# Last stage: the normalised rows made by ScalarE, in the turn of their own batch

### What does this kernel compute?

```python
def _layernorm(x, axis=-1, eps=1e-05):
    m = jnp.mean(x, axis=axis, keepdims=True)
    v = jnp.var(x, axis=axis, keepdims=True)
    return (x - m) / jnp.sqrt(v + eps)
...
    x = x + _L0_xattn_ref(ctx_2048, _layernorm(x, axis=-1), L0_xattn_b, itok_Bx1_68_817)
    x = x + _L0_ffn_ref(_layernorm(x, axis=-1), ...)          # attention and 8 experts, top 2
    # last stage:
    x = x + _L1_xattn_ref(_layernorm(x, axis=-1), ctx_2048, mask_BxS2_if0, ...)
    x = x + _L1_ffn_ref(_layernorm(x, axis=-1), ...)
...
def _L1_xattn_ref(embeds, patch_embeds, patch_lens, W_in, b_in, g_res, g_init):
    h = rmsnorm(embeds, g_res)                                # mean square + 1e-5
    h = jnp.einsum('bld,ed->ble', h, W_in) + b_in
    h_patch = rmsnorm(patch_embeds, g_init)
    return _hnet_depool(h, h_patch, patch_lens)               # rows of a scan, picked by a patch matrix, + h
def _L1_ffn_ref(x, kernel, input_scale, kernel_scale, bias):  # fp8 quantised x @ kernel + bias
```

### What was edited?

The normalised rows `xh` are computed by ScalarE as `res * factor + shift`, where `shift = -mean * factor`; before, VectorE subtracted the mean and multiplied by the factor. GpSimd makes the negated mean and the offset, in two operations of its own beside the two for the factor. ScalarE makes `xh` of batch t in turn t, between `qv` and `mt`; VectorE made it at the start of turn t+1.

```diff
-        HD = Steps(sem("h_dve"), "xh x3")
+        HD = Steps(sem("h_dve"), "x3")
+        HX = Steps(sem("h_act_rows"), "xh")
...
-        HP = Steps(sem("s_pool"), "vv r12")
+        HP = Steps(sem("s_pool"), "vv negmean r12 shift")
...
                     passed(pool, SD, "aggr", t, 0)
                     pool.tensor_scalar(rh[:, 0, :], mvh[:, :, 1], 1.0 + EPS, EPS * EPS, ALU.mult, ALU.add).then_inc(HP.sem, 1)
+                    pool.tensor_scalar(negmean[:], mvh[:, :, 0], -1.0, None, ALU.mult).then_inc(HP.sem, 1)
                     passed(pool, HP, "vv", t, 0)
-                    passed(pool, HD, "xh", t, 1)
+                    passed(pool, HX, "xh", t, 1)
                     pool.tensor_tensor(rh[:, 1, :], rh[:, 0, :], halfneg[:], ALU.pow).then_inc(HP.sem, 1)
+                    passed(pool, HP, "r12", t, 0)
+                    pool.tensor_tensor(shift[:], negmean[:], rh[:, 1, :], ALU.mult).then_inc(HP.sem, 1)
                 if t.on(-1):
                     gather(t, -1, 1)
...
                 if t.on(0):
+                    passed(act, HP, "shift", t, 0)
+                    passed(act, HE, "t", t, 0, 1)
+                    for tt in range(QT):
+                        last = act.activation(xh[:, tt, :].unsqueeze(1), res[:, bass.ds(t.b(0) * QT + tt, 1), :], ACT.Identity,
+                                              scale=rh[:, 1, tt:tt + 1], bias=shift[:, tt:tt + 1])
+                    last.then_inc(HX.sem, 1)
                     passed(act, AE, "mt", t, 0)
...
-                if h:
-                    tok = [res[:, bass.ds(t.b(1) * QT + tt, 1), :] for tt in range(QT)]
-                    passed(v, HP, "r12", t, 1)
-                    passed(v, HE, "t", t, 1, 1)
-                    for tt in range(QT):
-                        last = v.tensor_scalar(xh[:, tt, :].unsqueeze(1), tok[tt], mvh[:, tt, 0:1], rh[:, 1, tt:tt + 1], ALU.subtract, ALU.mult)
-                    last.then_inc(HD.sem, 1)
...
                     passed(v, SD, "stats", t, 0)
-                    passed(v, HD, "xh", t, 1)
+                    passed(v, HX, "xh", t, 1)
...
-                    passed(pe, HD, "xh", t, 1)
+                    passed(pe, HX, "xh", t, 1)
```

More of the change, by code:

```diff
@@ L1493, in last_phase @@
         sth, mvh, rh = sb("sth", [P, QT, 6]), sb("mvh", [P, QT, 2]), sb("rh", [P, 2, QT])
+        negmean, shift = sb("negmean", [P, QT]), sb("shift_c", [P, QT])
         xh, nt = sb("xh_c", [P, QT, D]), sb("nt", [P, KD, S])
```

### What did one profiled run look like?

One profiled execution on the slowest core, in us unless ns is written; L12 is line 12 of the kernel. 1 busy time (PEld: TensorE's weight loads), 2 busy tenths in 40 slices (PEclk: granted clock), 3 DMA queues, 4 the chain that ended last, 5 costly groups with the idle time before them and its releaser, 6 DMA issues. The chain is left out here.

```text
span 1626.9 us, 40347 instructions
## 1 busy us (share of the span) xinstructions
PE 1389.1 (85%) x12384; PEld 919.4 (57%) x12385; DVE 1090.3 (67%) x2886; ACT 721.7 (44%) x1429; POOL 524.8 (32%) x653
## 2 busy tenths in 40 slices
PE   1799989998999889998898719999999999957775
PEld 1244545454554445454455318888888888845554
DVE  4566787777777878778864246566674555548886
ACT  1355556554555556555552214343434444412332
POOL 4212233323423243332321124444440000046662
PEclk9678899989899999999997559999999999977887
DMA  2200010110011010110000053333321111133331
GB/s 79 87 12 27 21 40 21 39 32 26 19 39 39 20 38 19 39 39 19 20 14 14 14 163 111 97 93 106 109 85 45 45 45 45 34 96 95 116 114 58
DMA packets 64492, 88.41 MB, mean 54 GB/s; under 512 B 7587, under 2 KB 52019, under 8 KB 64438
## 3 DMA queue, kind: packets, MB, share of 16 engines
q1 hardware_dynamic: 42566, 44.95, 9.0%
q0 software_dynamic: 10176, 31.47, 6.5%
q10 hardware_dynamic: 11696, 11.27, 2.0%
HBM read 56.70 MB, written 30.97 MB: 54 GB/s over the span
## 5 line engine op out<-in xcount | busy, mean ns | idle before, releaser
L439 ACT ACTIVATE prob<-s 128x512 f32<-128x512 f32 (+1 forms) x512 | 273.0, 545 | 255.5 <-PE s L884 144.2
L578 DVE TENSOR_REDUCE negm_x<-s 128x2 f32<-128x512 f32 x256 | 170.9, 681 | 68.8 <-PE s L854 67.8
L1397 DVE CAST hid_h<-hf 128x256 bf16<-128x256 f32 x312 | 104.2, 336 | 155.9 <-ACT hf L1332 153.9
L578 DVE TENSOR_REDUCE negm_c<-s 128x2 f32<-128x256 f32 (+1 forms) x256 | 138.3, 550 | 86.0 <-PE s L856 84.1
L1454 PE MATMUL hb<-nx_h,w_h 128*128 128x256 bf16 x624 | 171.6, 275 | 8.3 <-ACT hf L1332 5.4
L1332 ACT ACTIVATE hf<-hb,b 128x256 f32<-128x256 f32 x312 | 135.3, 474 | 95.6 <-PE hb L1454 76.1
L1469 PE MATMUL yb<-w_h,hid_h 128*128 x624 | 170.0, 272 | 8.0 <-DVE hid_l L1400 7.3
L1454 PE MATMUL hb<-nx_l,w_h 128*128 128x256 bf16 x624 | 171.3, 274 | 0.0
L1454 PE MATMUL hb<-nx_h,w_l 128*128 128x256 bf16 x624 | 171.2, 274 | 0.0
L1469 PE MATMUL yb<-w_h,hid_l 128*128 x624 | 170.0, 272 | 0.0
L1469 PE MATMUL yb<-w_l,hid_h 128*128 x624 | 170.0, 272 | 0.0
(11 more groups left out here) (289 smaller groups left out, 2963.1 us busy)
## 6 DMA issues: line engine op xcount, KB each, us to landing
wf<-in_fc POOLq DMA_DIRECT2D x28, 512.0 KB, 4.3
xt<-xs SPq DMA_DIRECT2D x39, 256.0 KB, 2.7
ys<-yt ACTq DMA_DIRECT2D x39, 256.0 KB, 2.2
ctxb<-in_ctx SPq DMA_DIRECT2D x16, 512.0 KB, 3.7
res<-in_x SPq DMA_DIRECT2D x16, 256.0 KB
u_d<-uo SPq DMA_DIRECT2D x16, 256.0 KB, 2.3
u<-u_d SPq DMA_DIRECT2D x16, 256.0 KB, 2.8
out<-out_t SPq DMA_DIRECT2D x16, 256.0 KB, 2.5
```

The costliest lines, as they stand in the source:

```text
L439: act.activation(prob[:, n % NPT, :, lo:S], s2[n % 2][:, :, lo:S], ACT.Exp).then_inc(p_full, 1)
L578: v.tensor_reduce(negm[k][:, qq, h0:h0 + 3:2], s1[n % 2][:, :, 0:keys], AX.X, ALU.max, negate=True).then_inc(s1_free, 1)
L1397: v.tensor_copy(hid[0][:, f, :], hf[:, f % NH, :]).then_inc(s_hi, 1)
```

### How fast was the old version?

| | before |
|---|---|
| time, median of 3 runs | 1621.61 us (1612.25 to 1627.3) |
| profiled execution: its own time, span | 1628.61 us, 1626.9 us |
| busy in the span: TensorE, VectorE | 1389.1 us (85%), 1090.3 us (67%) |
| busy in the span: ScalarE, GpSimd | 721.7 us (44%), 524.8 us (32%) |
| last stage, first gather to the end of the span | about 1431 to 1627 us |

### What did the forecast say?

The prediction took the closed chain through GpSimd's factor and gathers to bound the last stage, not VectorE; two added operations cost about 0.65 us a turn, 15 x 0.65 = 9.8 us, giving 1631 us, 0.6% slower (range 1620 to 1642 us).

### Did it help?

New time over old: 1.0093, so slower.

| | before | after |
|---|---|---|
| time, median of 6 runs | 1618.53 us (1612.06 to 1628.61) | 1639.7 us (1626.81 to 1645.11) |
| ratio to before | 1 | 1.0093, 95% interval 1.0054 to 1.0131 |
| profiled execution: its own time, span | 1628.61 us, 1626.9 us | 1640.35 us, 1638.7 us |
| last stage in the profile, first gather to the end of the span | 1431.3 to 1626.9: 195.6 us | 1428.8 to 1638.7: 209.9 us |
| one turn of the hardware loop, mean of 11 | 10.73 us | 11.72 us |

The kernel is 0.9% slower. The profiles place it: the last stage is 14.3 us longer, while in these two executions everything ahead of it took 2.5 us less. Of the 14.3 us, 11 x 0.99 = 10.9 us lie in the turns of the hardware loop, 2.5 us in the four turns written out ahead of it (40.87 to 43.41 us, from the end of the first batch's second add), and 1.0 us in the drain behind the last add (28.2 to 29.2 us).

A forecast was written before the change was run, and what follows sets the result against it.

The forecast's parts named there:

- What bounds the turn: Last stage: closed chain from second add through GpSimd's factor and gathers sets the turn; VectorE idles 0.93 us for gathered rows.
- Nothing gained from the freed VectorE: Last stage: taking the normalised rows, 0.80 us a turn, off VectorE only lengthens its 0.93 us idle stretch.
- The slack: Last stage: VectorE has about 0.9 + 0.8 us to absorb ScalarE's matrix copy and later activations coming about 1 us later.
- The price of the two operations: GpSimd before second gathers: negated mean 0.15 us, offset 0.19 + 0.23 us, issue 0.1 us; about 0.65 us a turn.
- The number of turns: Last stage: 15 turns pass through the chain, each about 0.65 us longer, 9.8 us in all.
- The way to the other side: Last stage: gathers issue faster while VectorE is quiet, some 0.5 us a turn back, about 1621 us; no separate chance given.
- The drain: End of the last stage, after the last gather: stays about as it was.

### Why was the prediction right in direction and short in size?

**Main cause.** The change puts two small GpSimd operations into the closed chain that sets the turn of the last stage: second add, first pair of gathers, factor, second pair of gathers, landing, second add. With these two operations alone added to the kernel before, the rows still made by VectorE, the turn of the loop rose from 10.73 to 11.62 us and the last stage by 12.2 us, of 14.3 us for the whole change (ratio 1.0057, interval 1.0017 to 1.0096). With the rows on ScalarE and without the two operations (the offset held at zero, so that the mean is not subtracted), the ratio was 0.9982 (0.9945 to 1.0020). With the same two operations behind the second pair of gathers it was 0.9978 (0.9940 to 1.0016). It is their place, not their work and not the move of the rows, that costs.

**What bounds the turn.** The prediction said that the chain through GpSimd sets the turn and VectorE does not. The chain of waits after the change still runs that way, the second add waits for the gathered rows in every turn of the loop, and these three runs bear it out. The other direction is not symmetrical. With the rows on ScalarE and no operation added, the last gather started 0.55 us sooner behind the factor and the turn was only 0.11 us shorter; with VectorE's rounding constant put into PSUM in the kernel before, 0.47 us sooner and the turn no shorter. In both the rows came later behind their gather: from the start of the last gather to the start of the second add it was 3.51 and 3.54 us, where it was 3.07 us before. In the slowest of these turns (4.36 us) SyncE's loads of `u` and `plug` were issued within 0.6 us of that gather, but no run moves them alone, so why the rows came later is open. VectorE's own work, with the wait for `y`, ended last in two of the 11 turns with the rows on ScalarE, and in none with the constant in PSUM.

**Nothing gained from the freed VectorE.** Right as to the time. Wrong as to where the 0.80 us goes: it was to lengthen VectorE's wait for the gathered rows. That wait shrank, from 8.0 us in 9 times to 5.6 us in 10, and the wait for ScalarE's `y` grew from 1.7 us in 3 times to 14.6 us in 10 (over 9.3 and 9.4 turns). The normalised rows took ScalarE 1.09 us (forecast 0.84), and that its later results are wanted only in the next turn is no slack for `y`: VectorE wants it early there, ahead of the second add. TensorE has a part in the longest waits: in the three turns with a wait of 1.9 us, the product that `y` is made from took 1.03 us in place of 0.61 us; over the 11 turns TensorE's mean granted clock was 0.79 of full speed, where it was 0.85 before. The slack was just enough; in five turns about 0.3 us were left of it.

**The price of the two operations, the term that was mis-sized.** The prediction took 0.65 us a turn, 15 times, 9.8 us. The loop's turn grew by 0.99 us: 0.87 us from the factor's first operation to the last gather, 0.12 us behind it. Piece by piece: the power starts 0.10 us later after the first operation of the factor (forecast 0.15); from the power's end to the gather it is 0.86 us in place of 0.19, so +0.67 (forecast 0.52, with 0.1 us for the issue, for which no row stood; it took 0.29 us more); the power itself is 0.53 us longer and the first gather 0.42 us shorter (forecast: no change in either). 0.10 + 0.67 + 0.53 - 0.42 = 0.88 us. That the forecast came so near is in part luck, since the two pieces that it did not see largely cancel. The bare price was nearly right: with VectorE's rounding constant in PSUM, where GpSimd's operations ran at their free lengths, the chains of the two kernels differ by 3.60 - 2.98 = 0.62 us. The missing part is that GpSimd stands still behind VectorE: 3.45 - 2.98 = 0.47 us a turn before, all of it on the first gather, and 4.32 - 3.60 = 0.72 us after, 0.53 us on the power and 0.19 us on the negated mean. The prediction priced the power by a row in which it had just slipped in ahead of VectorE's addition; the negated mean pushes it 0.1 us later, 0.02 us behind the start of that addition.

The Trainium skill states this under "Who interferes with whom" in "SBUF — State Buffer": a VectorE instruction with two SBUF inputs contends with a GpSimd instruction that reads SBUF, and whichever starts first holds what they share for the whole instruction. For the GpSimd instruction that starts second the traces agree: 1.25 us for the power that started 0.02 us behind such an addition, 0.72 us for the one that started 0.09 us ahead of it, and 0.19 us for an offset that started amid an addition with one input in PSUM, against 0.74 us for one that started 0.01 us into one with both in SBUF. That GpSimd holds VectorE for the whole instruction when it starts first they do not show: the addition that started 0.09 us into the power of 0.72 us took 0.69 us, as it did with one input in PSUM. The same section has a VectorE addition of this kind leave a DMA issued by GpSimd alone, since making its descriptors needs only the write side (inferred there). Here the two differ: the indirect gather took 1.50 us where it started 0.11 us behind `qq` with two SBUF inputs and 1.04 to 1.08 us with one, and the measurement decides.

**The number of turns.** 15 passes was right, but they are not alike. The 11 turns of the hardware loop gave 10.9 us. In the first two written-out turns VectorE has nothing to round and the turn grew by 0.4 and 0.2 us; all four together gave 2.5 us.

**The way to the other side.** The prediction's rival was that the gathers issue faster once VectorE no longer makes the rows, which would give 0.5 us a turn back. The first gather did get 0.42 us shorter. But it did so too with the rows still on VectorE and only the two operations added (1.16 us): it starts later, past the end of VectorE's `qq`. And what it gave back the power took. With the rows moved and no operation added the gather took 1.04 us too: it started 0.02 us behind `qq` there and not 0.11 us. In two written-out turns of the kernel before, with the rows on VectorE, it starts and lasts just so, so it is the moment of its start and not the quiet on VectorE; and the turn gained only 0.11 us.

**The sum.** 1631 us was forecast, 0.6% slower; the median is 1639.7 us, and the ratio says 0.9% (0.5% to 1.3%). The drain was to stay as it was; it took 1.0 us more, and over the eight kernels it lies between 28.2 and 29.8 us. What is left open: 2.1 us of the last stage appear only with both parts of the change together (209.9 us against 207.8 us). Half of them lie in the turns of the loop, where the rows came later behind the last gather (3.18 us against 3.00 us); no run shows why.

### What carries over to other kernels?

Follow the closed chain that sets the period of a loop and look at what a change adds between two of its links, not at which engine gets relief: 0.80 us taken from an engine beside the chain gave nothing, and two operations of 0.2 us on it cost 0.9 us a turn; behind the gathers the same two cost nothing that the times show. Small GpSimd operations cost what the wait, the issue and VectorE's neighbour make of them, so price them from several rows, and ask for each whether it will start ahead of or behind a VectorE addition of two SBUF tiles. Where one stretch of a chain is shortened, look whether the next one keeps its length: half a microsecond a turn taken out ahead of the last gather here bought a tenth or nothing, since the gathered rows then came later.

### What did the runs show of the hardware that was not expected?

- A GpSimd operation on 128 x 2 elements that started 0.01 to 0.02 us behind a VectorE addition of two SBUF tiles (0.69 us) was about 0.53 us longer: the offset took 0.74 us in place of 0.20 us, the power 1.25 us in place of 0.72 us. An indirect gather that started 0.11 us behind such an addition took 1.50 us in place of 1.04 us. With one of the addition's inputs in PSUM all of them ran at their short times.
- The gather is not held at every start behind such an addition: where it started 0.02 us behind `qq` it took 1.04 us, and `qq` took 0.75 us in place of 0.69 us.
- The negated mean took 0.42 us behind VectorE's `qb` with input and output in SBUF, and 0.23 us behind the same operation writing PSUM; that operation itself went from 0.43 to 0.69 us on VectorE.
- In the hardware loop the gather was issued 0.48 us after an offset of 0.20 us but 0.17 us after one of 0.74 us, and in the written-out turns 0.16 us after one of 0.20 us: in the loop, part of the issue seems to be hidden behind a long operation ahead of it; no run tests this alone.
